# Row-major adjacency tables in a graph network kernel, with the cells, the clears and the scatter placed on other engines

## What was changed

- The tables are stored row-major, with cell `row * 1280 + col`. Before, each tile of 128 rows was one contiguous block, 5 KB per partition; now the load of a tile gathers ten pieces of 512 bytes per partition.
- The cells are computed on VectorE by one instruction per table instead of twelve integer instructions on GpSimd.
- The zeros are one whole table row per partition, held in the first `adj` slot. `adj_in` is cleared from the ScalarE queue at the very start, `adj_out` from the SyncE queue after the first tiles of SELF0 are loaded.
- GpSimd only issues the indirect transfers, unrolled, straight from the index and count arrays, with no copies and no waits for earlier batches.
- `repeats` runs one batch ahead of before, and in MEAN0 both adjacency sums run one tile ahead.

```diff
-        zeros = sb("zeros", [P, ZEROS], F32)
+        falls, long = mult, loops
+        zeros = adj[:, 0, :].bitcast(F32)
@@ load_adj, SyncE
-                elif q == MEAN0 and not first:
+                elif q == MEAN0 and first:
+                    sp.wait_ge(batch_ready, NT)
+                elif q == MEAN0:
+                    sp.wait_ge(acc_full, q * NT + t - SLOTS + 1)
                     sp.wait_ge(dsum_part, t - SLOTS + 1)
...
-                table = (adj_out if q == GCN_AGG else adj_in).rearrange("(a p b) o -> a p (b o)", p=P, b=BLOCK)
-                sp.dma_start(adj[:, s, :].bitcast(F32), table[bass.ds(t, 1), :, :].rearrange("a p b -> (a p) b")
+                table = (adj_out if q == GCN_AGG else adj_in).rearrange("(b p d) o -> p b (d o)", p=P, d=BLOCK)
+                sp.dma_start(adj[:, s, :].bitcast(F32).rearrange("p (b r) -> p b r", r=P), table[:, :, bass.ds(t * P, P)]
                              ).then_inc(adj_full[s], 16)
+            def clear_out():
+                sp.wait_ge(zeros_ready, 1)
+                for a in range(NT):
+                    sp.dma_start(adj_out.rearrange("(a p d) o -> a p (d o)", p=P, d=BLOCK)[a, :, :], zeros).then_inc(cleared_out, 16)
@@ the order of SyncE
                     if q == MEAN0:
-                        for s in range(SLOTS):
-                            sp.wait_ge(scattered[s], 16 * EC // SLOTS)
+                        sp.wait_ge(scattered_in, 16 * EC)
+                        sp.wait_ge(cleared_out, 16 * NT)
...
+                if q == SELF0:
+                    clear_out()
                 other_tiles(q)
@@ GpSimd
+            nc.gpsimd.memset(zeros, 0.0).then_inc(zeros_ready, 1)
...
-            def edge_cells():
...
-            def clear(table, a, done):
...
-            def scatter(table, cleared, index, counts, scattered_before):
...
+            def scatter(table, index, counts, done, after_repeats):
+                for j in range(EC):
+                    if after_repeats and j % BATCH == 0:
+                        pool.wait_ge(batch_ready, j // BATCH + 1)
+                    pool.indirect_dma_start(
+                        table, bass.IndirectOffsetOnAxis(ap=index[0:EP, j:j + 1], axis=0),
+                        counts[0:EP, j:j + 1], None, bounds_check=CELLS - 1, oob_is_err=False,
+                    ).then_inc(done, 16)
...
-            scatter(adj_in, cleared_in, idx_in, mult, 0)
+            pool.wait_ge(cleared_in, 16 * NT)
+            scatter(adj_in, idx_in, mult, scattered_in, True)
...
-            scatter(adj_out, cleared_out, idx_out, loops, 1)
+            scatter(adj_out, idx_out, loops, scattered_out, False)
@@ ScalarE, its first instructions
+            act.wait_ge(zeros_ready, 1)
+            for a in range(NT):
+                act.dma_start(adj_in.rearrange("(a p d) o -> a p (d o)", p=P, d=BLOCK)[a, :, :], zeros).then_inc(cleared_in, 16)
@@ VectorE
-            def edge_parts():
...
+            def edge_cells():
+
+                for index, row_of, col_of in ((idx_in, e_src, e_dst), (idx_out, e_dst, e_src)):
+                    nc.vector.scalar_tensor_tensor(index[0:EP, :], row_of[0:EP, own], float(BLOCK), col_of[0:EP, own],
+                                                   ALU.mult, ALU.add).then_inc(cells_ready, 1)
...
                     if q == MEAN0:
                         nc.vector.tensor_scalar(z, z, 0.0, None, ALU.max).then_inc(relu_done, 1)
-                        sum_out(t, s)
...
-            dve.wait_ge(cell_step, CELL_STEPS)
+            dve.wait_ge(cells_ready, 2)
+            repeats(0)
...
-                    if q == MEAN0:
-                        sum_in(t, pair, s)
+                    if q == MEAN0 and not last:
+                        sum_in(t + 1, pair + s, 1 - s)
+                        sum_out(t + 1, 1 - s)
...
-                        if q == NEIGH0:
-                            repeats(t)
                         return
                     if q == NEIGH0:
-                        repeats(t)
+                        repeats(t + 1)
...
+                if q == MEAN0:
+                    sum_in(0, 0, 0)
+                    sum_out(0, 0)
```

More of the change, by code:

```diff
@@ L32, in build @@
     SLOTS = 2
-    CELL_STEPS = 12
     LAG = 2
@@ L39, in build @@
     PAIR_KEYS = BLOCK // EC
-    ZEROS = 2 * P
     KEY_LOAD = 1000
@@ L99, in build @@
         repeat = sb("repeat", [P, 4, BATCH], F32)
-        idx_slot = sb("idx_slot", [P, SLOTS, BATCH], I32)
-        mult_slot = sb("mult_slot", [P, SLOTS, BATCH], F32)
         bad = sb("bad", [P, 4], F32)
@@ L117, in build @@
         scrap_act = sb("scrap_act", [P, 1], F32)
-        scrap_pool = sb("scrap_pool", [P, 1], F32)
         ones = sb("ones", [P, 1], F32)
@@ L125, in build @@
         e_src = bias[:, HALO:2 * HALO].bitcast(I32)
-        e_part = [*(bias[:, 2 * HALO + i * EC:2 * HALO + (i + 1) * EC].bitcast(I32) for i in range(3)), mult[:, :].bitcast(I32)]
-        falls, long = (idx[:, :].bitcast(F32) for idx in (idx_in, idx_out))
-        assert 2 * HALO + 3 * EC <= D
+        falls, long = mult, loops
+        zeros = adj[:, 0, :].bitcast(F32)
+        assert 2 * HALO <= D
         raw_slots = [raw[:, 0, :], raw[:, 1, :], outb[:, 0, :], outb[:, 1, :]]
@@ L146, in build @@
         prep = sem("prep")
-        parts_ready = sem("parts_ready")
-        cell_step = sem("cell_step")
+        cells_ready = sem("cells_ready")
         bad_ready = sem("bad_ready")
@@ L158, in build @@
         batch_ready = sem("batch_ready")
-        batch_copied = sem("batch_copied")
-        scattered = [sem(f"scattered{s}") for s in range(SLOTS)]
+        scattered_in = sem("scattered_in")
+        scattered_out = sem("scattered_out")
         wt_turned = sem("wt_turned")
@@ L336, in other_tiles @@
             def other_tiles(q):
+                if q in AGG:
+                    for t in range(SLOTS, NT):
+                        tile(q, t, t // SLOTS, t % SLOTS)
+                    return
                 with sp.Fori(1, PAIRS - 1) as i:
@@ L371, in _ @@
                     if q == MEAN0:
-                        for s in range(SLOTS):
-                            sp.wait_ge(scattered[s], 16 * EC // SLOTS)
+                        sp.wait_ge(scattered_in, 16 * EC)
+                        sp.wait_ge(cleared_out, 16 * NT)
                     if q == GCN_AGG:
-                        for s in range(SLOTS):
-                            sp.wait_ge(scattered[s], 16 * EC)
+                        sp.wait_ge(scattered_out, 16 * EC)
                     for s in range(SLOTS):
@@ L419, in clear @@
-            def clear(table, a, done):
-                block = table.rearrange("(a p b) o -> a p (b o)", p=P, b=BLOCK)[bass.ds(a, 1), :, :]
-                pool.dma_start(block.rearrange("a p (c z) -> (a p) c z", z=ZEROS),
-                               zeros[:, :].unsqueeze(1).broadcast_to([P, BLOCK // ZEROS, ZEROS])).then_inc(done, 16)
-            def scatter(table, cleared, index, counts, scattered_before):
[L426 to L452, removed]
@@ L454, in _ @@
-            edge_cells()
+            def scatter(table, index, counts, done, after_repeats):
[6 more added lines that the diff above has]
+                    ).then_inc(done, 16)
@@ L455, in _ @@
             pool.wait_ge(ones_ready, 2)
-            pool.wait_ge(raw_full[raw_slot(0, KD - 1)], raw_wait(0, KD - 1, 0))
-            for a in range(NT):
-                clear(adj_in, a, cleared_in)
             pool.wait_ge(flag_ready, 1)
@@ L469, in _ @@
                                    ).then_inc(keys_in, 16)
-            scatter(adj_in, cleared_in, idx_in, mult, 0)
+            pool.wait_ge(cleared_in, 16 * NT)
+            scatter(adj_in, idx_in, mult, scattered_in, True)
             pool.wait_ge(cleared_out, 16 * NT)
-            diagonal = bass.AP(tensor=adj_out.tensor, offset=0, ap=[[BLOCK + 1, P], [P * BLOCK + P, NT]])
+            diagonal = bass.AP(tensor=adj_out.tensor, offset=0, ap=[[BLOCK + 1, P], [P * (BLOCK + 1), NT]])
             pool.dma_start(diagonal, ones_nt[:, :], allow_slow_non_contiguous=True).then_inc(diagonal_set, 16)
             pool.wait_ge(diagonal_set, 16)
-            scatter(adj_out, cleared_out, idx_out, loops, 1)
+            scatter(adj_out, idx_out, loops, scattered_out, False)
         @block.scalar
@@ L804, in _ @@
                 if c == 0:
-                    edge_parts()
+                    edge_cells()
             edge_form()
-            dve.wait_ge(cell_step, CELL_STEPS)
+            dve.wait_ge(cells_ready, 2)
+            repeats(0)
             for q in range(8):
```

## The computation

```python
deg_inv = 1.0 / max(segment_sum(1, dst), 1)
def sage(h, W_self, W_neigh, b):
    mean = segment_sum(h[src], dst) * deg_inv[:, None]
    return h @ W_self + mean @ W_neigh + b
h = relu(sage(x, W_self0, W_neigh0, b0))
x = layernorm(x + sage(h, W_self1, W_neigh1, b1))
# the last layer: edges (row=src, col=dst) and a self loop for every node
h = x @ W.T + b
deg = segment_sum(1, row)
out = segment_sum((deg[row] * deg[col]) ** -0.5 * h[col], row)
return layernorm(x + out)
```

## Baseline

| | before |
|---|---|
| median of 3 runs | 971.13 us |
| the profiled execution, span | 967.2 us |
| TensorE (PE) busy | 862.6 us, 89% |
| VectorE (DVE) busy | 375.5 us, 39% |
| ScalarE (ACT) busy | 121.9 us, 13% |
| GpSimd (POOL) busy | 445.3 us, 46% |
| HBM read, written | 104.08 MB, 64.53 MB |

### One profiled run, no edit

One profiled execution on the slowest core, in us unless ns is written; L12 is line 12 of the kernel. 1 busy time (PEld: TensorE's weight loads), 2 busy tenths in 40 slices (PEclk: granted clock), 3 DMA queues, 4 the chain that ended last, 5 costly groups with the idle time before them and its releaser, 6 DMA issues.

```text
span 967.2 us, 11423 instructions
## 1 busy us (share of the span) xinstructions
PE 862.6 (89%) x3926; PEld 712.2 (74%) x3926; DVE 375.5 (39%) x583; ACT 121.9 (13%) x132; POOL 445.3 (46%) x422
## 2 busy tenths in 40 slices
PE   5999999999200299999999999999999999999996
PEld 4888888888200188788888888887888888888885
DVE  5556681111000067772222522223656433334545
ACT  4111140110000001102111400000111111110000
POOL 5448887777777478877777885000000000000000
PEclk9999999999655599999999999999999999999999
DMA  7965677886211456746446765655665311204542
GB/s 269 345 214 165 232 264 231 261 250 213 54 28 28 154 173 221 243 125 236 132 131 196 256 203 174 208 190 202 255 225 188 118 55 45 90 32 142 180 175 106
DMA packets 63409, 169.39 MB, mean 175 GB/s; under 512 B 15762, under 2 KB 24204, under 8 KB 63380
## 3 DMA queue, kind: packets, MB, share of 16 engines
q1 hardware_dynamic: 28212, 104.09, 32.2%
q10 hardware_dynamic: 21360, 51.26, 14.0%
q0 software_dynamic: 13808, 13.65, 7.0%
HBM read 104.08 MB, written 64.53 MB: 174 GB/s over the span
## 4 chain that ended last, share of the span: by engine, by line
PE 61%; POOL 17%; issue 15%; DVE 3%; DMA 2%; POOLq 1%; ACT 0%; SPq 0%; ACTq 0%; DVEq 0%
PE acc L876 34%; PE acc L916 24%; POOL adj_in L441 14%; PE turned L845 2%; DMA adj<-adj_in 1%; PE acc L898 1%; POOL adj_in L422 1%; POOL adj_out L422 1%; DVE in_part L678 1%; DVE outb L776 1%; DMA bias<-in_src 0%; ACT w_hi L499 0%; POOLq L441 0%; DMA adj_in<-mult_slot,idx_slot 0%; PE count L912 0%
## 5 line engine op out<-in xcount | busy, mean ns | idle before, releaser
L916 PE MATMUL acc<-u_hi,adj 128*128 128x512 f32 x580 | 181.6, 394 | 86.3 <-DMA adj<-adj_in 84.6
L876 PE MATMUL acc<-w_hi,xt_hi 128*128 128x512 f32 x800 | 250.2, 394 | 1.0 <-DVE xt_lo L585 0.9
L876 PE MATMUL acc<-w_hi,xt_lo 128*128 128x512 f32 x800 | 248.7, 392 | 0.0
L876 PE MATMUL acc<-w_lo,xt_hi 128*128 128x512 f32 x800 | 238.6, 390 | 0.0
L441 POOL DMA_INDIRECT adj_in<-mult_slot,idx_slot x160 | 200.5, 1253 | 54.0 <-issue 54.0
L441 POOL DMA_INDIRECT adj_out<-mult_slot,idx_slot x160 | 199.9, 1250 | 51.6 <-issue 51.6
L916 PEld LDWEIGHTS acc<-u_hi,adj 128*128 128x128 f32 x580 | 108.5, 189 | 109.5 <-DMA adj<-adj_in 85.4
L916 PE MATMUL acc<-u_lo,adj 128*128 128x512 f32 x580 | 179.7, 391 | 0.0
L876 PEld LDWEIGHTS acc<-w_lo,xt_hi 128*128 128x128 f32 x800 | 150.2, 188 | 31.6
L876 PEld LDWEIGHTS acc<-w_hi,xt_lo 128*128 128x128 f32 x800 | 150.1, 189 | 30.8
L876 PEld LDWEIGHTS acc<-w_hi,xt_hi 128*128 128x128 f32 x800 | 149.1, 189 | 31.4 <-DVE xt_lo L585 1.1
(11 more groups left out here) (103 smaller groups left out, 382.0 us busy)
## 6 DMA issues: line engine op xcount, KB each, us to landing
adj<-adj_in SPq DMA_DIRECT2D x20, 640.0 KB, 4.8
xt_hi_scr<-xt_hi ACTq DMA_DIRECT2D x20, 512.0 KB, 3.4
xt_lo_scr<-xt_lo ACTq DMA_DIRECT2D x20, 512.0 KB, 4.4
xt_hi<-xt_hi_scr SPq DMA_DIRECT2D x20, 512.0 KB, 4.6
xt_lo<-xt_lo_scr SPq DMA_DIRECT2D x20, 512.0 KB, 6.8
self_scr<-outb ACTq DMA_DIRECT2D x20, 512.0 KB, 5.9
xin<-self_scr SPq DMA_DIRECT2D x20, 512.0 KB, 5.5
xin<-y_scr SPq DMA_DIRECT2D x20, 512.0 KB, 4.2
```

The lines of the kernel that those rows point to most:

```text
L876: ins = nc.tensor.matmul(acc[:, s, cols], left[:, s, k * P:(k + 1) * P], right[:, k, cols], start=(i == 0), stop=(i == len(steps) - 1))
L916: ins = nc.tensor.matmul(acc[:, s, cols], a, typed(part[0:n_k, k, cols]), start=(k == 0 and part is u_hi), stop=(k == NT - 1 and part is u ...
```

## On the chip

Run time stayed within half a per cent, down by 0.45%.

| | after | before |
|---|---|---|
| median of 13 runs | 966.97 us (963.72 to 970.27) | 971.08 us (967.13 to 973.48) |
| ratio, 95% interval | 0.9955 (0.994 to 0.9971) | |
| profiled execution, span | 966.8 us | 967.2 us |
| TensorE busy | 868.5 us | 862.6 us |
| GpSimd busy | 405.7 us | 445.3 us |

The change makes the kernel about 4 us (0.45%) faster, where 38 us had been forecast. The two profiled spans differ by only 0.4 us: each is one execution, and the profiled one of after took 968.54 us, in the upper half of its 13 runs. So stages are compared within the profiles, and kernels by their medians.

What follows compares the result with a forecast made beforehand. The prediction took GpSimd's chain to bound the kernel up to MEAN0 and TensorE after it. An earlier MEAN0 (36 us) plus sums ahead (4) minus loads in small pieces (2) made 38 us less: 933 us, range 918 to 950.

Steps and rivals of the forecast that it cites:

- the scatter into `adj_in`: GpSimd's chain up to MEAN0: without clears, copies and waits between batches 248 us, some 18 less than 266.
- The sums one tile ahead: In MEAN0: the sums one tile ahead should give back some 4 us.
- the loads in pieces of 512 bytes: In MEAN0: adjacency loads expected to stay hidden behind 9.2 us of products per tile, with 2 us lost in all.
- The start: Ahead of the scatter: clears go out at about 3 us, beside the weights, and the first scatter comes at 42 us.
- TensorE's delays ahead of MEAN0: Weights and NEIGH0 some 10 us later, SELF0's loads held up a little; TensorE has 84 us of slack there.
- the forecast 297 us: Begin of MEAN0: 297 instead of 333 us, 36 us less.
- the landing of the last transfer and the load: Between scatter and MEAN0: the scatter would end near 290 us and MEAN0 begin at 297.

## Afterwards

### Why the prediction was wrong

The forecast was 933 us (918 to 950), 38 us less than before; measured were 966.97 us against 971.08. The direction was right, by 0.45% where 3.9% was forecast, and the place was right: the scatter into `adj_in` bounds the kernel up to MEAN0. Three terms of the sum failed.

**The main cause: pauses in the unrolled scatter.** The forecast took the scatter into `adj_in` to last 248 us, 18 us less than before, since clears, copies and batch waits leave it. They did leave it. But the unrolled scatter counts all transfers of a table on one semaphore, and before every 39th transfer GpSimd paused, four times in `adj_in`, for 17.9 us in all; from first to last start it took 268.3 us against 266.6 before. With nothing changed but the count, on two semaphores in batches of 16 as in the kernel before, the pauses were gone, the scatter took 250.5 us and the kernel 950.14 us, 16.8 less. A wait for earlier transfers on top gave 950.11 us, so the wait isn't what matters. Two more instructions per transfer left the pauses at the same transfers, so it isn't the length of the code. A second semaphore alone isn't enough either: changing it with every transfer left four pauses (959.21 us), and after every 48 left three (962.48 us). That the counting decides is shown; why, and what fills up after 39 transfers, stays open. The kernel before never had more than 16 in a row on one semaphore, so nothing in its trace showed the pause.

**The sums one tile ahead cost time instead of giving some back.** The forecast gave MEAN0 4 us for them and took 2 off for the loads in pieces of 512 bytes, which makes about 97 us. MEAN0 lasted 104.6 us, against 98.8 before. With both sums put back it lasted 98.9 us and the kernel took 963.31 us, 3.7 less. Before, the sum of 1.5 us behind the eviction covered the time in which ScalarE prepared the next weights; moved ahead of the eviction, it leaves VectorE idle for 1.9 us there. VectorE's tile grew from 9.6 to 9.9 us and sets the pace, where TensorE's products need 9.2 us: 2.4 us over the stage. As the ninth eviction comes late, the first rows of NEIGH1 are loaded late too, and TensorE waits 5.3 us for them, against 0.3 with the sums put back: from the ninth eviction to the last the stage takes 12.6 us instead of 10.4, another 2.2 us. The forecast counted which wait was taken away and not what the moved work had been covering. The remaining 1.3 us stand at the stage's head, where TensorE comes from its idle time with the clock at 0.5 (1.2 GHz) and rises to 1.0 (2.4 GHz): the first 36 products took 11.32 us in this execution and 10.00 before, with a mean granted clock of 0.71 and 0.85 over 12 us. How much of MEAN0 this really costs stays open: with two semaphores the clock was 0.85 and these products took 9.81 us, and MEAN0 still lasted 104.0 us.

**The start was 6 us off.** The first transfer of the scatter was forecast at 42 us and came at 47.7, against 58.6 before, so 10.9 us were gained. Clears and loads did share the DMA engines, at 353 GB/s in the first 24 us. But the small loads of the edges landed only at 23.3 us instead of 7.5, and the last weights at 37.7, and the flag and the first batch of `repeats` stand behind the last weight split on VectorE. No run takes this term apart further.

**What held, and by how much.** TensorE's delays ahead of MEAN0 cost nothing, as forecast, but the forecast had them far too small: NEIGH0 some 10 us later and SELF0 held up a little, where TensorE waited 19.0 us at the start instead of 3.3 and 15.7 us behind the clears of `adj_out`, and ended SELF0 39.7 us later. 36.2 us of slack are left; with MEAN0 at the forecast 297 us it would have been about 8. The adjacency tile in pieces of 512 bytes landed in 6.14 us ahead of MEAN0 instead of 5.40, and stayed hidden behind 9.2 us of products: with the sums back in their place MEAN0 lasted 98.9 us against 98.8 before, so these loads cost about 0.1 us, where the forecast took off 2 us for them.

The sum, in the two profiled executions: forecast -38; start +5.7; scatter and the load behind it +22 (17.9 of it the pauses; 2.5 because even without pauses the scatter takes 250.5 us and not 248; 1.8 because the landing of the last transfer and the load take 8.8 us, where the forecast, from 290 to 297 us, left 7, though they had taken 8.1 before); MEAN0 +7.8; the stages behind it +2.2. That comes to -0.3 us, where the spans differ by -0.4. Of the 2.2 us 1.6 lie in MEAN1, where the granted clock was 0.98 against 1.00 before. It was back at 1.00, and MEAN1 at its old length, in the execution with two semaphores.

### What to carry to other kernels

Where an engine issues transfers back to back from a bound chain, look at the idle time before each and not at the mean: 160 times the spacing of two neighbours missed 18 us that came at a fixed count. Unrolling or simplifying a loop also changes how completions are counted; here two semaphores in batches of 16 were worth 17 us. Before work is moved ahead on an engine, ask which wait it covers where it stands, and whether the buffer that it reads comes free later. No run has both the two semaphores and the sums in their old place, so whether the 17 us and the 4 us add up isn't shown.

### What the runs showed of the hardware

- Indirect transfers of 125 elements from GpSimd: 1.19 us each and 0.30 us between them. On one semaphore a pause of 2.3 to 7.0 us comes before every 39th, in both tables. In `adj_in` the shortest, 2.38 us, came where the DMA engines were nearly idle (share 0.03), and the last transfer of the table landed 2.64 us after its start; the longest, 6.99 us, came beside the clears and loads of SELF0 (share 0.98).
- Completions counted on two semaphores in batches of 16 left no pause, with a wait for earlier batches (950.11 us) or without (950.14 us). Changing the semaphore with every transfer left four pauses, after every 48 three.
- Two memsets of one element between two transfers cost almost nothing: the median spacing went from 1.50 to 1.51 us.
- Beside clears of 6.5 MB issued from ScalarE's queue, small loads that SyncE issued at the same time came late: the last of the edges took 15.78 us to land instead of 4.07. No run leaves the clears out.
